# Single fp32 projections in a three-block transformer kernel, with its output's transfers first and another order in some quads

## The chip, the cores and the metric

The kernel runs as one program on one core of a Trainium2 chip. The metric is the device time of one execution in microseconds (us). The time before is the median of three runs, 882.66 us (881.51 to 885.08).

## The reference

Four batches of 256 rows of width 256 pass three blocks: cross-attention to a context of 4096 rows per batch (16 heads of 16), a causal linear attention with exponential features, and a gated feed-forward of width 768 with integer weights. Cut to what matters:

```python
# block 1, per batch: x is 256x256, ctx is 4096x256
Q = layernorm(x) @ Wq.T + bq
K = ctx @ Wk.T + bk
V = ctx @ Wv.T + bv
x = x + softmax(Q K^T / 4, per head) V @ Wh.T + bh
# block 2: q, k, v = layernorm(x) @ Wqkv + bqkv; q and k are scaled to length 1 by head,
# feat = exp(clip(proj * sqrt_2s - s, -20, 20)) * weight; causal sums of feat_q . feat_k v
x = x + (causal linear attention) @ Wout + bout
# block 3
h = silu(layernorm(x) @ wg.T / 127) * (layernorm(x) @ wu.T / 127)
x = x + h @ wd.T / 127
```

Everything is fp32. K and V of 4 x 4096 context rows are the largest projections.

## The kernel before

**Tiling.** A batch's context is cut into 8 chunks of 512 rows, so there are 32 chunks, `q = 8 b + p`. A chunk has 16 steps; a step is one tile of 128 context rows and one group of 4 heads. A step has a score product (4 matmuls into `ps_s`, `score`, L855), an exponential on ScalarE (ACT, L1281, 128x1024, into one of 5 `probs` buffers) and a value product (4 matmuls into `ps_o`, `value_product`, L843; each takes a group of 32 columns of the array). `ps_s` has two buffers, so the score product of step n waits for the exponential of step n-2.

**Number formats.** A matmul of fp32 operands stands as two MATMUL records in the trace for each one that the program issues; one of fp32r operands stands as one. Keys are projected (`project`, L652) as three fp32r matmuls, high x high, low x high, high x low; so are values (`project_values`, L697). The parts are cut on VectorE (DVE): `cut` (L1356, L1358) copies the high part and subtracts it for the low one. `split_ctx` does so for each chunk of the context (`ctx_raw` to `ctx_hi`, `ctx_lo`), the preamble for `wk` and `wv`, stage "ln2T" for the input of the feed-forward, whose gate and up products (`gu0` to `gu5`, L802) take two fp32r matmuls each. The value products are plain fp32 in both kernels, the score products fp32r.

**Work beside the steps.** In chunk q the projections of later chunks are woven in: the values of chunk q+1 at steps 3 and 5 (a "pair", two row tiles of 256 columns, two parts of the contraction each), the keys of chunk q+2 at steps 9 and 13 (512 columns, two parts of the contraction). The tables `AT` and `HEAD_AT` say at which step of a batch (0 to 127) each stage of the batch before (its "tail": "o", "on", "yT", "wh", ... "down") and of the next one (its "head") is placed. "o" copies the attention's sums from `ps_o`, the SP queue writes them to `oscr` (four DMAs, L412) and reads them back regrouped (two DMAs, L501), "on" (DVE) scales them to `y`, and "yT" (PE) transposes `y`.

**Order on PE.** Each engine runs its instructions in the order written. PE goes by quads, 4 steps. In the quads of the stages "feat" and "A" (36 in all, batches 1 to 3) it goes two scores, slots, two values, twice. In all others: two scores, four values (of the four steps before), two scores, then the slots (projections and stages) of the four steps. 36 quads of the whole program hold no stage at all, 25 of them in batch 0, which has no tail.

**Order on SP.** The DMA queue of SP also waits in order. Per chunk it issues the three stacking DMAs of the next chunk's keys (L455), the next load of context (L436) and the writes of keys (L443). At the first chunk of batches 1 to 3, `load_x`, `write_output` and `regroup_output` stand behind the stacking DMAs.

**After batch 3** a last tail with its own code runs alone, in which each of six `last_gates` and `last_down` takes turns with `cut` on DVE.

## Time and profile before

| | us |
|---|---|
| median of three runs | 882.66 |
| the profiled execution | 883.44 |
| its span, first to last instruction | 881.7 |
| PE (TensorE matmul) busy | 822.9 |
| ACT busy | 542.9 |
| DVE busy | 421.3 |

The profile is of one execution. Its span is 1.7 us short of its own time; the rest lies around the program's instructions. PE is the busiest engine, but busy time of PE overstates: matmuls are pipelined and a record of 256 columns lasts 283 ns where the next one starts 118 ns later. Durations on the path are therefore read from the starts of successive records or from the chain of waits, which counts each moment once.

### The profile page before, as it was taken

What the parts mean: (1) busy time and instruction counts of PE and PEld (TensorE: products, weight loads), DVE (VectorE), ACT (ScalarE), POOL (GpSimd) and SP (SyncE); (2) the same over time, 40 slices, a digit from 0 to 9 for tenths busy, and PEclk for the clock granted to TensorE, in tenths of its full rate; (3) what the DMA queues carried; (4) which work ended last, traced back from release to release, by engine and by line L of the source; (5) the groups of instructions that cost most, each with busy time, mean ns of one, the idle gap of its engine ahead of it and who ended that gap; (6) DMA issues with size and microseconds to landing.
All of it is one profiled execution on the core that took longest, in us unless ns stands there. A gap on an engine that the chain in (4) does not pass through costs nothing.

```text
span 881.7 us, 20397 instructions
## 1 busy us (share of the span) xinstructions
PE 822.9 (93%) x8739; PEld 564.8 (64%) x8739; DVE 421.3 (48%) x720; ACT 542.9 (62%) x598; POOL 51.2 (6%) x84
## 2 busy tenths in 40 slices
PE   6899999998999999997999999999899999989775
PEld 5666666665666666775666666767566666647654
DVE  7433236443644447533654445553474434402655
ACT  2478887775577665756467766676457667681231
POOL 1054000000000000000000000000000000000110
PEclk9899999999999999999899999999899999999998
DMA  7477754656343345237443334544614334202000
GB/s 234 177 247 248 239 181 168 204 167 181 121 156 133 132 160 194 97 120 197 140 145 144 145 111 134 171 150 150 180 67 173 106 123 151 97 1 61 1 1 16
DMA packets 64137, 123.95 MB, mean 141 GB/s; under 512 B 23144, under 2 KB 35048, under 8 KB 60520
## 3 DMA queue, kind: packets, MB, share of 16 engines
q1 hardware_dynamic: 61768, 117.92, 39.8%
q0 software_dynamic: 1984, 4.40, 1.9%
q8 instruction: 71, 1.16, 0.5%
q10 hardware_dynamic: 288, 0.26, 0.1%
q14 instruction: 26, 0.21, 0.1%
HBM read 80.09 MB, written 40.37 MB: 137 GB/s over the span
## 4 chain that ended last, share of the span: by engine, by line
PE 72%; DVE 9%; DMA 7%; issue 4%; SPq 3%; ACT 2%; DVEq 1%; POOL 1%; POOLq 0%; ACTq 0%
PE ps_o L843 22%; PE ps_s L855 15%; PE ps_pa L652 9%; PE ps_pa L697 9%; PE ps_pa L790 2%; PE ps_pa L802 2%; DMA oscr<-qk 2%; DMA feat<-oscr 2%; PE ps_pa L815 2%; PE ps_pa L727 2%; PE ps_pa L781 1%; PE ps_pa L767 1%; DMA feat<-o2scr 1%; ACT probs L1281 1%; SPq L412 1%
## 5 line engine op out<-in xcount | busy, mean ns | idle before, releaser
L1281 ACT ACTIVATE probs<-ps_s 128x1024 f32<-128x1024 f32 x512 | 497.9, 1023 | 246.2 <-PE ps_s L855 240.1
L843 PE MATMUL ps_o<-probs,values 128*17 128x256 f32 x4096 | 252.9, 381 | 0.0
L855 PEld LDWEIGHTS ps_s<-qstack,kstack 64*128 64x128 f32 x2048 | 139.5, 185 | 100.7 <-ACT probs L1281 52.2
L855 PE MATMUL ps_s<-qstack,kstack 64*128 64x256 f32 x2048 | 193.6, 307 | 6.3 <-ACT probs L1281 6.3
L843 PEld LDWEIGHTS ps_o<-probs,values 128*17 128x17 f32 x4096 | 103.4, 97 | 97.0 <-issue 6.9
L1370 DVE TENSOR_SCALAR kparts<-ps_pa,b_heads 128x512 fp32r<-128x512 f32 x64 | 48.0, 751 | 115.0 <-PE ps_pa L652 114.9
L1387 DVE TENSOR_TENSOR values<-ps_pa,bv_pair 128x512 f32<-128x512 f32 x64 | 44.2, 690 | 90.3 <-PE ps_pa L697 90.0
L697 PE MATMUL ps_pa<-wv_hi,ctx_hi 128*128 128x256 f32 x256 | 79.4, 310 | 3.0 <-DVE wv_lo L1358 2.2
L697 PE MATMUL ps_pa<-wv_lo,ctx_hi 128*128 128x256 f32 x256 | 72.4, 283 | 0.0
L697 PE MATMUL ps_pa<-wv_hi,ctx_lo 128*128 128x256 f32 x256 | 72.4, 283 | 0.0
L652 PE MATMUL ps_pa<-ctx_hi,wk_hi 128*128 128x512 f32 x128 | 57.5, 449 | 0.0
L697 PEld LDWEIGHTS ps_pa<-wv_hi,ctx_hi 128*128 128x128 f32 x256 | 48.6, 190 | 11.3 <-issue 2.6
L652 PE MATMUL ps_pa<-ctx_lo,wk_hi 128*128 128x512 f32 x128 | 51.6, 403 | 0.0
L652 PE MATMUL ps_pa<-ctx_hi,wk_lo 128*128 128x512 f32 x128 | 51.5, 402 | 0.0
L1372 DVE SCALAR_TENSOR_TENSOR kparts<-ps_pa,b_heads,kparts 128x512 fp32r<-128x512 f32 x64 | 48.1, 751 | 5.0
L697 PEld LDWEIGHTS ps_pa<-wv_hi,ctx_lo 128*128 128x128 f32 x256 | 48.8, 191 | 1.1 <-issue 0.7
L697 PEld LDWEIGHTS ps_pa<-wv_lo,ctx_hi 128*128 128x128 f32 x256 | 48.8, 190 | 0.0
L1358 DVE TENSOR_TENSOR ctx_lo<-ctx_raw,ctx_hi 128x1024 fp32r<-128x1024 f32 x32 | 39.2, 1226 | 2.4
L1585 DVE TENSOR_TENSOR amat<-ps_pa,causal 128x768 f32<-128x768 f32 x24 | 22.9, 956 | 20.8 <-PE ps_pa L790 20.8
L1593 DVE TENSOR_TENSOR amat<-kfeat,ps_pa 128x256 f32<-128x256 f32 x18 | 7.6, 421 | 49.1 <-ACT kfeat L1264 48.9
L652 PEld LDWEIGHTS ps_pa<-ctx_hi,wk_hi 128*128 128x128 f32 x128 | 24.6, 192 | 8.5 <-issue 0.6
L1170 POOL TENSOR_TENSOR rstd<-veps,half_power 128x2 f32<-128x2 f32 x10 | 6.9, 692 | 392.2 <-DVE veps L1400 392.2
(277 smaller groups left out, 781.0 us busy)
## 6 DMA issues: line engine op xcount, KB each, us to landing
kstack<-kscr SPq DMA_DIRECT2D x96, 512.0 KB, 5.4
kscr<-kparts SPq DMA_DIRECT2D x64, 512.0 KB, 2.7
ctx_raw<-ctxT SPq DMA_DIRECT2D x32, 512.0 KB, 6.8
qstack<-qscr SPq DMA_DIRECT2D x12, 256.0 KB, 3.3
qscr<-qparts SPq DMA_DIRECT2D x4, 512.0 KB, 4.6
oscr<-qk SPq DMA_DIRECT2D x14, 128.0 KB, 5.5
o2scr<-qk SPq DMA_DIRECT2D x12, 128.0 KB, 2.4
feat<-oscr SPq DMA_DIRECT2D x8, 136.0 KB, 3.8
```

Source lines behind the costliest of these rows:

```text
L652: last = mm(bank[:, :], w[:, k, j * P:(j + 1) * P], a[:, k, :], start=(k == 0 and n == 0), stop=(k == CI - 1 and n == 2))
L697: last = mm(ps_p[:, t * D:(t + 1) * D], a[:, k, rows], w[:, k, :], start=(t == 0 and k == 0 and n == 0), stop=(k == CI - 1 and n == 2), sk ...
L727: last = mm(bank[:, t * n:(t + 1) * n], xT[:, k, t * P:(t + 1) * P], w[:, k, col:col + n], start=k == 0, stop=k == CI - 1)
L790: last = mm(bank[:, e * 512 + at:e * 512 + at + S - first], kfeat[rows64, f % 2, n % 2, first:first + P], feat[rows64, f % 2, n % 2, 0, fi ...
L843: last = mm(ps_o[32 * j:32 * j + DH + 1, g * S:(g + 1) * S], values[par][:, i, head_of_step(g, j), :], prob[:, j * S:(j + 1) * S], start=b ...
L855: last = mm(ps_s[s % 2][:, j * S:(j + 1) * S], kstack[par][rows, u, i * P:(i + 1) * P], queries[rows, u, :], start=True, stop=True)
L1281: nc.scalar.activation(probs[n % AHEAD][:, :], ps_s[n % 2][:, :], ACT.Exp, scale=float(DH) ** -0.5).then_inc(fast["exp_done"], 1)
L1358: return v.tensor_tensor(lo, src, hi.bitcast(FP32), ALU.subtract)
L1370: v.tensor_scalar(kparts[:, 0, j, :], bank[:, :], bias, None, ALU.add)
L1372: v.scalar_tensor_tensor(kparts[:, 1, j, :], bank[:, :], bias, kparts[:, 0, j, :].bitcast(FP32), ALU.add, ALU.subtract).then_inc(c["k_out" ...
L1387: v.tensor_tensor(values[q % 2][:, 2 * pair:2 * pair + 2, :, 0:DH].rearrange("p t h d -> p (t h) d"), ps_p[:, :].rearrange("p (n d) -> p n ...
L1585: last = v.tensor_tensor(amat[:, n % 2 * 2:n % 2 * 2 + 2, :], bank[:, :].rearrange("p (e k) -> p e k", e=2)[:, :, 0:3 * P], causal[:, :].u ...
```

## The change

- Keys and values are projected with one plain fp32 matmul in the place of three fp32r ones, from the context as it lands. `cut` and `split_ctx` are gone from the fast path. Three chunk buffers form a ring: `load_chunk` waits for the values of the chunk three before to be projected.
- The gate and up products take one plain fp32 matmul in the place of two fp32r ones (`xnT`); so do those of the last tail, where the down products take one in the place of two fp32r ones and lose their `cut`.
- At the start of a batch SP issues `load_x`, `write_output` and `regroup_output` ahead of the stacking DMAs. "on" moves from step 9 to 8, and its check of the denominators runs behind the signal that `y` is there.
- In quads without stages the order is two scores, three values, two scores, one value, slots.

```diff
@@ tables
-SPLIT_SLOT = 15
+RING = 3
-AT = {"o": 1, "on": 9, "yT": 12, ...
+AT = {"o": 1, "on": 8, "yT": 12, ...
@@ SP
+            def load_chunk(q):
+                if q >= RING:
+                    sp.wait_ge(fast["v_proj"], (q - RING + 1) * PAIRS)
+                sp.dma_start(chunks[q % RING][:, :, :], chunk_of(q // NCH, q % NCH * CH)
+                             ).then_inc(fast["chunk_in"][q % RING], 16)
...
-                    if q + 1 < B * NCH:
-                        stack_keys(fast, q + 1, 1 - p % 2, (fast["scores"], q * STEPS) if q else None)
                     if p == 0 and b:
                         load_x(fast, b - 1,
                                *([(fast["operand"], fast.at("operand", tail_of(b - 2), "down"))] if b > 1 else []))
                         write_output(fast, tail_of(b - 1))
                         regroup_output(fast, b - 1)
+                    if q + 1 < B * NCH:
+                        stack_keys(fast, q + 1, 1 - p % 2, (fast["scores"], q * STEPS) if q else None)
                     if q + 3 < B * NCH:
-                        load_ctx(fast, NCH, q + 3)
+                        load_chunk(q + 3)
@@ PE, keys (project)
-                    k = part
-                    for n, (w, a) in enumerate(((wk[0], hi), (wk[1], hi), (wk[0], lo))):
-                        last = mm(bank[:, :], w[:, k, j * P:(j + 1) * P], a[:, k, :],
-                                  start=(k == 0 and n == 0), stop=(k == CI - 1 and n == 2))
+                    last = mm(bank[:, :], wk_sb[:, part, j * P:(j + 1) * P], chunk[:, part, :],
+                              start=part == 0, stop=part == CI - 1)
@@ PE, values (project_values)
-                        for n, (a, w) in enumerate(((hi, wv[0]), (lo, wv[0]), (hi, wv[1]))):
-                            last = mm(ps_p[:, t * D:(t + 1) * D], a[:, k, rows], w[:, k, :],
-                                      start=(t == 0 and k == 0 and n == 0), stop=(k == CI - 1 and n == 2),
-                                      skip_group_check=True)
+                        last = mm(ps_p[:, t * D:(t + 1) * D], chunks[q % RING][:, k, rows], wv_sb[:, k, :],
+                                  start=t + k == 0, stop=k == CI - 1, skip_group_check=True)
@@ PE, gate and up (the last tail's alike)
-                    for i, w in enumerate((wg_r, wu_r)):
+                    for i, w in enumerate((wg_sb, wu_sb)):
                         for k in range(CI):
-                            for part in range(2):
-                                last = mm(bank[:, i * S:(i + 1) * S], w[:, k, n * P:(n + 1) * P],
-                                          x_parts[part][:, k, :], start=k + part == 0, stop=k + part == CI)
+                            last = mm(bank[:, i * S:(i + 1) * S], w[:, k, n * P:(n + 1) * P], xnT[:, k, :],
+                                      start=k == 0, stop=k == CI - 1)
@@ PE, before the first projection of values
-            pe.wait_ge(setup_dve, 3)
+            pe.wait_ge(wv_in, 16)
@@ PE, quads that are not those of "feat" and "A"
-                            values_up_to(n)
+                            if any(stages_of(b, p * STEPS + s + t) for t in range(QUAD)):
+                                values_up_to(n)
+                            else:
+                                values_up_to(n - 1)
                             for t in (2, 3):
                                 fast_scores(b, q, s + t)
+                            values_up_to(n)
@@ DVE
-                if s == SPLIT_SLOT and q + 3 < B * NCH:
-                    split_ctx(fast, q + 3, 1 - p % 2)
...
-                    check_rows()
+                    dve.drain()
                     for t in range(ST):
                         last = scaled_rows(t)
+                    last.then_inc(c["operand"], 1)
+                    check_rows()
+                    return
@@ DVE, the last tail
-                v.scalar_tensor_tensor(hid[:, k, :], gate_e[:, k % 2, :], 1.0, hid[:, k, :], ALU.add, ALU.mult)
-                dve.drain()
-                if k >= HALF // 2:
-                    dve.wait_ge(*product_of(f"gu{HB - 1}"))
-                cut(last_part(k, 0), last_part(k, 1), hid[:, k, :]).then_inc(last_vector, 1)
+                v.scalar_tensor_tensor(hid[:, k, :], gate_e[:, k % 2, :], 1.0, hid[:, k, :], ALU.add, ALU.mult
+                                       ).then_inc(last_vector, 1)
```

How the instructions stand on PE, in a quad of batch 0 that projects keys. `x8` is two steps' scores, `x16` four steps' values. Before; the three rows of L652 stand twice in the program:

```order
134 L855 MATMUL ps_s<-qstack,kstack 128x256 x8
135 L843 MATMUL ps_o<-probs,values 17x256 x16
136 L855 MATMUL ps_s<-qstack,kstack 128x256 x8
137 L652 MATMUL ps_pa<-ctx_hi,wk_hi 128x512
138 L652 MATMUL ps_pa<-ctx_hi,wk_lo 128x512
139 L652 MATMUL ps_pa<-ctx_lo,wk_hi 128x512
```

The same place after:

```order
47 L848 MATMUL ps_s<-qstack,kstack 128x256 x8
48 L836 MATMUL ps_o<-probs,values 17x256 x12
49 L848 MATMUL ps_s<-qstack,kstack 128x256 x8
50 L836 MATMUL ps_o<-probs,values 17x256 x4
51 L650 MATMUL ps_pa<-ctx,wk_sb 128x512 x2
```

The second pair of scores stands one value step earlier, a block of one value step has come between it and the projection, and six matmuls of the projection are two.

On SP, at the first chunk of batch 1, before:

```order
46 L443 DMA kscr<-kparts 128x2x512 x2
47 L455 DMA kstack<-kscr 32x4096 x3
48 L462 DMA xs<-x 128x2x256
49 L412 DMA oscr<-qk 128x1x256 x4
50 L501 DMA feat<-oscr 128x17x16 x2
51 L436 DMA ctx_raw<-ctxT 128x2x512
```

and after:

```order
46 L444 DMA kscr<-kparts 128x2x512 x2
47 L463 DMA xs<-x 128x2x256
48 L404 DMA oscr<-qk 128x1x256 x4
49 L502 DMA feat<-oscr 128x17x16 x2
50 L456 DMA kstack<-kscr 32x4096 x3
51 L438 DMA ctx<-ctxT 128x2x512
```

The three stacking DMAs now stand behind the way of the output through `oscr`, and the load of context behind them as before.

## Rows read from the trace of the kernel before

**Rows 1.** The page's busy times, and waits of ACT and PE for each other.

```profile
PE 822.9 (93%) x8739; PEld 564.8 (64%) x8739; DVE 421.3 (48%) x720; ACT 542.9 (62%) x598; POOL 51.2 (6%) x84
...
ACT probs L1281 <- PE ps_s L855: 240.1, 228, 21.3
PE ps_s L855 <- ACT probs L1281: 6.3, 11, 1.2
```

**Rows 2.** Chain of waits, batch 0: start us, us, what; x counts records.

```profile
82.65 1.85 PE ps_o L843 x32
84.50 0.66 PE ps_s L855 x8
85.16 1.59 PE ps_pa L652 x6
86.75 0.71 PE ps_s L855 x8
87.47 1.85 PE ps_o L843 x32
...
96.43 0.68 PE ps_s L855 x8
```

**Rows 3.** Chain of waits: blocks of 12 fp32r and of plain fp32 records.

```profile
94.81 1.62 PE ps_pa L697 x12
...
153.60 1.92 PE ps_pa L746 x8
...
227.69 1.91 PE ps_pa L767 x4
...
231.03 1.72 PE ps_pa L767 x4
```

**Rows 4.** Groups by line and shape, PE: ... xcount | busy us, mean ns | idle before.

```profile
L767 PE MATMUL ps_pa<-wqkv_sb,xT 128*128 128x512 f32 x24 | 11.6, 605 | 0.0
```

**Rows 5.** Chain of waits, blocks of two steps' values.

```profile
301.93 0.99 PE ps_o L843 x16
```

**Rows 6.** Timeline of ACT, exponentials: start us, us, engine line op, shapes, [idle before].

```profile
84.97 1.94 ACT L1281 ACTIVATE probs<-ps_s 128x1024 f32<-128x1024 f32 x2 [0.59 <-PE ps_s L855]
87.23 1.94 ACT L1281 ACTIVATE probs<-ps_s 128x1024 f32<-128x1024 f32 x2 [0.32 <-PE ps_s L855]
```

**Rows 7.** Chain of waits, the gate and up products of one block.

```profile
368.13 0.96 PE ps_pa L802 x8
```

**Rows 8.** Chain of waits, start of batch 1.

```profile
193.89 2.67 DMA kscr<-kparts
...
198.99 0.68 SPq L412
...
201.71 4.64 DMA oscr<-qk
...
206.78 4.73 DMA feat<-oscr
```

**Rows 9.** Timeline there, DVE and PE, [idle before <-releaser]; waits of PE.

```profile
192.18 0.80 PE L855 MATMUL ps_s<-qstack,kstack 64*128 64x256 f32 x8
...
195.86 1.23 DVE L1534 COPY qk<-ps_o 128x1024 f32<-128x1024 f32 x1
...
212.76 1.02 DVE L1431 TENSOR_TENSOR y<-feat,rden 128x256 f32<-128x256 f32 x2
213.84 0.66 PE L719 MATMUL ps_pa<-ident,y 128*128 128x128 f32 x4 [3.88 <-DVE y L1431]
...
PE ps_pa L719 <- DVE y L1431: 12.5, 3, 4.5
```

**Rows 10.** Stretches: bounds, us, busy of PE, PEld, DVE, ACT, POOL (x), PEclk, DMA.

```profile
214.00:218.00 4.00, 4.00 (x15) 3.23 (x15) 2.12 (x4) 0.00 (x0) 0.00 (x0) 0.63 0.32 125
419.00:423.00 4.00, 4.00 (x12) 3.15 (x11) 1.78 (x3) 0.00 (x0) 0.00 (x0) 0.50 0.06 23
624.00:628.00 4.00, 4.00 (x12) 3.24 (x12) 1.44 (x2) 0.00 (x0) 0.00 (x0) 0.50 0.22 84
...
sum 120.00, PE 112.85 PEld 79.93 DVE 62.48 ACT 79.24 POOL 3.46; mean PE 18.81 PEld 13.32 DVE 10.41 ACT 13.21 POOL 0.58
```

**Rows 11.** Timeline, preamble: the first projection of values.

```profile
25.34 0.58 PE L697 MATMUL ps_pa<-wv_hi,ctx_hi 128*128 128x256 f32 x1 [2.16 <-DVE wv_lo L1358]
```

**Rows 12.** Chain of waits, the last tail's feed-forward.

```profile
859.75 0.69 DVE x_hi L1356
...
861.27 1.22 PE ps_s L1016 x8
...
874.47 0.42 DVE y L1804
```

More of the change, by code:

```diff
@@ L678, in project_keys @@
                 for part in range(CI):
-                    project(fast, ("k", j, part), q, q % 2, keys_bank(q, j))
+                    project(fast, ("k", j, part), chunks[q % RING], keys_bank(q, j))
             def project_values(q, pair):
@@ L1023, in last_down @@
                 for t in range(ST):
-                    for part in range(2):
-                        last = mm((ps_p, ps_a)[t][:, 0:D], last_part(k, part)[:, t * P:(t + 1) * P], wd_r[:, k, :],
-                                  start=k + part == 0, stop=k + part == HB)
+                    last = mm((ps_p, ps_a)[t][:, 0:D], hid[:, k, t * P:(t + 1) * P], wd_sb[:, k, :],
+                              start=k == 0, stop=k == HB - 1)
                     if k == HB - 1:
@@ L1111, in _ @@
                         project_free(c, unit, 0, 0)
[L1112 removed]
+                        project(c, unit, chunks[0])
                 with pe.Fori(0, B) as b:
```

103 lines of the change are left out of this document (41 added, 62 removed).

## The prediction

> **What bounds the kernel now.** I read the busy times first, then who waits for whom. PE is busy 93% of the span, ACT 62%, DVE 48%. ACT waits 240.1 us for score products; PE waits 6.3 us for ACT [rows 1]. So PE sets the pace. Since PE's busy time hides pipelining, I then followed the chain of waits through one quad: scores 0.71, values 1.85, scores 0.67, projection about 1.6, together 4.82 us from one block of values (82.65) to the next (87.47), PE following on PE without a gap [rows 2]. ACT's four exponentials take 2 x 1.94 us of such a quad and idle for the rest (0.59, 0.32) [rows 6]. Any time that a PE block gains or loses shows in full, as long as a quad's PE work stays above about 4 us. Where does PE stand still? At the start of batches 1 to 3 it waits 12.5 us for `y` [rows 9]; elsewhere little.
>
> **Projections of keys and values.** The question is what one plain fp32 matmul costs beside three fp32r ones. The trace has both in the same position, behind a block of scores. A plain fp32 matmul appears as two records: the program issues 12 of L767 in three tails and the trace has 24 [rows 4]. Four such records of 512 columns take 1.72 us when they follow other full-array work, 0.43 each, and 1.91 behind scores; eight of 256 columns take 1.92 behind scores (0.2 us for the change of block, 0.215 for each) [rows 3]. A key projection is two matmuls of 512 columns, so four records: 1.91 us, where six fp32r records take 1.59 [rows 2]. A value projection is four matmuls of 256 columns, so eight records: 1.92 against 1.62 for twelve [rows 3]. There are 64 of each: 64 x 0.32 + 64 x 0.30 = **+39.7 us**. In short, two passes twice as slow cost four units of array time, and three fp32r matmuls three. I allow 37 to 42, since some projections stand behind each other. The work taken off DVE (1.9 us for each of 32 chunks) lies beside PE and is worth nothing here, apart from the start of a batch, below.
>
> The Trainium skill ("Perfetto Trace Analysis", Engine Utilization) halves TensorE's peak for FP32_LOW_HIGH, to 153.6 G elements/s. This trace agrees for one record (128 x 512 in 0.43 us is 152 G/s), but shows two records to a matmul. If that were the whole price of an fp32 matmul, a projection would be cheaper than now; that is a rival below.
>
> **Gate and up products.** A block is eight fp32r records now, 0.96 us [rows 7]; it becomes four fp32 matmuls, eight records at 0.215 = 1.72. Eighteen blocks in three tails, + 0.76 each: **+14 us**, 11 to 14, as DVE and ACT wait for some of them and PE for these.
>
> **The quads without stages.** One block of four value steps costs 1.85 us [rows 2], two blocks of two cost 2 x 0.99 = 1.98 [rows 5]. So another block costs 0.13. The order S2 V3 S2 V1 has one block more, in 36 quads. In addition the second pair of scores comes at 0.67 + 1.42 = 2.09 us after the first, its second half at 2.4, and needs the second exponential, which ends 0.55 + 1.94 = 2.5 after the first pair's start: a wait of 0.1. Together 0.13 to 0.25 each, 36 x 0.2 = **+7 us** (2 to 9). I see nothing to gain: earlier scores feed ACT earlier, but ACT is not what ends the quad.
>
> **Output's transfers first.** Batch 1's first quad starts at 192.18 [rows 9]. There the chain goes: keys written (landed 196.56), three stacking issues, `xs`, then `oscr` from 198.99, its last landing 4.64 us after its issue ended, the read back 4.73, DVE, and PE at 213.84 after 3.88 us of idleness [rows 8, 9]. "o" itself starts only at 195.86, behind DVE's cut of a chunk. After the change "o" can start when the value block of that quad is done, at about 195.0 (192.2 + 0.7 + 1.85, and the signal), end at 196.3, and SP has nothing ahead of it: `oscr` issued by 198.9 (four issues of 0.65). With the slow landings of before, 4.64 and 4.73 and 0.4 of issue between, the rows are there at 208.7; with 1.4 us for the reciprocal and the scaling, `y` is ready at 210.1. PE reaches "yT" after three quads and most of a fourth: 192.2 + 3 x 5.15 + 3.2 = 210.8. So even the slow case fits, barely; without 1.5 MB of stacking in front I expect shorter landings. The idleness goes: -12.5. With it goes what the clock costs behind it: 4 us at a granted clock of 0.63, and 4 us each at 0.50 after the other two (0.50 is the level of 1.2 GHz), while PE had been idle for 3.9 to 4.5 us before [rows 9, 10]. 4 x (0.37 + 0.5 + 0.5) = 5.5. Together **-18 us**, -10 if part of the wait stays. The price: the stacking DMAs of the next chunk's keys start at about 203 in place of 196.6 and need 1.7 us of issues and some 5 to land: 210, while PE wants them after four quads, not before 213. Behind them the load of context and the writing of keys wait on SP; neither is late by this. "on" at step 8 holds DVE until the rows land, ahead of the keys that come out at step 9; by about 206 in the normal case these are not yet projected (quad three ends near 207.6). That costs nothing, and up to 2 us a batch with slow landings.
>
> **Small ones.** In the preamble PE waits 2.16 us for the cut of `wv` [rows 11]; most is then waited for the shift's DMA: **-1** (0 to -2). In the last tail, six turns from 859.75 to 874.47 are paced by DVE at 1.71 us [rows 12]. Without cuts the first copy ends 0.8 us sooner, but PE then has 6 x 1.72 + 6 x 0.86 = 15.5 us of fp32 work in a row: it ends near 876.4, **+2** (0 to +3). Around stages "wout" and "ln2T" PE idles 120 - 112.85 = 7 us in six stretches of 20 us (two in each of batches 1 to 3, from 325, 530 and 735) (the sum in [rows 10]); these waits are for DMA and DVE, and a slower PE in front covers some: **-3** (0 to -6).
>
> **Sum.** Against the profiled span: 881.7 + 39.7 + 14 + 7 - 18 - 1 + 2 - 3 = 922.4; with 1.7 around it 924.1. That execution lay 0.8 above the median of the runs, so I give **923.3 us**, 4.6% slower than 882.66. All terms at their low ends give 37 + 11 + 2 - 18 - 2 + 0 - 6 = +24, 907; at their high ends 42 + 14 + 9 - 10 + 0 + 3 + 0 = +58, 941.
>
> **Rivals.**
> 1. *A plain fp32 matmul costs one record.* Then a projection is 0.86 + 0.2 us, against 1.6: 128 x -0.54 = -69, the gates -0.1 x 18 = -2, the rest +7 - 18 - 1 - 3 = -15, the last tail -5; 882.7 - 91 = about **792 us**, faster. Against it: 24 records for 12 matmuls. The quad would be 4.5 us and still longer than ACT's 4. Chance 3%.
> 2. *PE is less of a bound than it looks.* The 0.2 us between blocks of different shape are 0.8 us of each quad, and with plain fp32 in both values and projection the change between these might be cheap; or releases from DVE that come sooner shorten the blocks. If 0.3 us go in each of 128 quads, 38 us of the sum are gone: 923.3 - 38.4 = **about 885 us**, within 0.5% or a little off. For it: I cannot see what the 0.2 are made of. Against it: behind other fp32r scores the plain fp32 block L767 pays the same 0.2 as L652 [rows 2, 3]. Chance 5%; beyond it, down to 870 by the same mechanism, 3%.
> 3. *The stall stays.* If the two hops take over 10.5 us, or the late stacking DMAs stop PE at the second chunk, the -18 is lost: **941 us**. It decides once `y` is later than 210.8. For it: barely fits with the old landings. Chance 9%.
> 4. *The forecast's own mechanism*, 907 to 941: chance 80%.
>
> **How the numbers follow.** The likeliest is the forecast, 923.3. The range 906 to 941 holds it and most of rival 3, some 86%, cut from the ends by what the sizes of unknown terms may miss, to a little over 80%. A measurement tells 0.5% from no change, 878.2 to 887.1. Slower by more: 0.80 + 0.09 + 0.02 of rival 2's first 5%, 0.91. Within: its other 0.03. Faster: rival 1 and the rest of rival 2, 0.03 + 0.03 = 0.06.
>
> **What would show it.** Right: the chain has key blocks of 4 records at 1.9 us and value blocks of 8 at 1.9, gate blocks of 8 at 1.7; quads without stages take 5.3 to 5.4 us, the others that project 5.1; PE does not wait for `y` at "yT" and the granted clock stays at 1.00 there; DVE is busy some 65 us less and nobody gains by it. Wrong: fewer records per plain matmul, blocks of less than 1.7 us, quads near 4.8, or PE waiting for exponentials or for stacked keys.

## The result

The changed kernel takes **923.88 us** (median of 4 runs, 923.14 to 924.18), the kernel before 882.71 beside it (881.51 to 885.08, 4 runs): ratio **1.046**, 95% interval 1.044 to 1.048. It is slower, and the time lies 0.6 us from the forecast of 923.3. The profiled execution took 924.18, its span is 922.5. The experiments below ran on other chips of the same kind, where the kernel before had medians of 883.3 to 886.5; each is compared with runs of before on its own chip, and traces are compared quad by quad. A few executions of the experiments and of before beside them were far longer than the rest (931 to 2578 us); medians, ratios and numbers of runs leave them out.

The page of after: busy times, shares of the chain that ended last, and the transfers of the output (KB each, median us from issue to landing).

```profile
PE 886.2 (96%) x8355; PEld 545.6 (59%) x8355; DVE 355.9 (39%) x637; ACT 542.3 (59%) x598; POOL 50.2 (5%) x84
...
PE 88%; DVE 4%; issue 3%; DMA 2%; ACT 1%; SPq 1%; POOL 0%; DVEq 0%; ACTq 0%; POOLq 0%
...
oscr<-qk SPq DMA_DIRECT2D x14, 128.0 KB, 2.6
...
feat<-oscr SPq DMA_DIRECT2D x8, 136.0 KB, 3.3
```

PE is busy 63 us longer than in [rows 1], DVE 65 less, and nearly nine tenths of the chain lie on PE. The group of ACT's waits for scores, which answers to the second row of [rows 1]:

```profile
ACT probs L1276 <- PE ps_s L848: 260.7, 199, 19.9
```

ACT waits 20 us longer for PE than before. The bound has not moved; it has become heavier.

The chain of waits in batch 0 (start us, us, what; x counts records), for comparison with [rows 2] and [rows 3]. L836 are the values' products, L848 scores, L692 the projection of values, L650 that of keys:

```profile
84.34 0.67 PE ps_s L848 x8
85.01 1.42 PE ps_o L836 x24
86.43 0.89 PE ps_s L848 x8
87.32 0.56 PE ps_o L836 x8
87.87 1.92 PE ps_pa L692 x8
89.80 0.67 PE ps_s L848 x8
...
93.32 1.91 PE ps_pa L650 x4
```

A projection is four records of 512 columns in 1.91 us, or eight of 256 in 1.92, as forecast from [rows 3]. The quad takes 89.80 - 84.34 = 5.46 us, against 4.82. The new order is there too, S2 V3 S2 V1, and its second pair of scores takes 0.89 where the first takes 0.67. The weight loads (PEld, the loading of a matmul's stationary operand, which runs beside PE) show why, in the brackets with idle time and releaser:

```profile
86.36 0.30 PEld L848 LDWEIGHTS ps_s<-qstack,kstack 64*128 64x128 f32 x4 [0.42 <-issue]
86.81 0.30 PEld L848 LDWEIGHTS ps_s<-qstack,kstack 64*128 64x128 f32 x4 [0.16 <-ACT probs L1276]
```

The second score of that pair waits for an exponential, and ACT was running without a pause since the quad's first score (timeline of ACT):

```profile
84.82 4.02 ACT L1276 ACTIVATE probs<-ps_s 128x1024 f32<-128x1024 f32 x4 [1.43 <-PE ps_s L848]
```

The start of batch 1, which answers to [rows 8] and [rows 9]: issues on SP's queue, then the scaling on DVE, then PE's transposes of `y` (now L713).

```profile
212.91 1.38 SPq L463 DMA_DIRECT2D xs<-x  x1
214.70 2.58 SPq L404 DMA_DIRECT2D oscr<-qk  x4
219.12 1.69 SPq L502 DMA_DIRECT2D feat<-oscr  x2
220.91 2.76 SPq L456 DMA_DIRECT2D kstack<-kscr  x3
...
223.96 1.05 DVE L1420 TENSOR_TENSOR y<-feat,rden 128x256 f32<-128x256 f32 x2
...
229.63 0.66 PE L713 MATMUL ps_pa<-ident,y 128*128 128x128 f32 x4
...
229.00:233.00 4.00, 4.00 (x26) 2.78 (x23) 1.57 (x3) 1.94 (x2) 0.00 (x0) 1.00 0.55 209
```

`y` is ready 4.6 us before PE takes it, the last row (a stretch: us, busy PE, PEld, DVE, ACT, POOL, then the granted clock) has the clock at 1.00 where [rows 10] had 0.63, and no wait of PE for `y` is left in these three places. The stacking, issued last, is not late for PE either: its three issues end at 223.7, they land in 5.4 us (median), and PE wants the keys at 233.7, when the next chunk's first quad starts; it waits for none.

### Where the 41 us are

Taking the start of every 16th score record as the start of a quad gives 128 quads in each trace, 32 a batch, which I count from 0. The differences of the span, sorted:

| part | quads | us |
|---|---|---|
| projections | +0.28 to +0.33 for each of 125, about 0.31 | +39 |
| gate and up | 18 blocks, 0.96 to 1.72 or 1.73 | +13.6 |
| order | 34 quads at +0.33; two without projections at -0.43 | +10.4 |
| starts of batches | 12.52, 13.92, 13.33 to 7.22 each, without the projection's 0.31 | -19.0 |
| preamble | first scores 29.48 to 27.51, then 2.5 lost in quad 0 to the clock | +0.6 |
| last tail | 92.63 to 93.98 behind the last quad's start | +1.35 |
| covered waits | some ten quads that grow by less than their projection | about -5 |

Rounded as they are, the rows add up to +41; the span goes from 881.7 to 922.5, +40.7. This is one trace of each kernel. Three places vary between traces of kernels whose code there is the same: quad 0 of batch 0 (6.27 to 8.89), quad 23 of batches 1 to 3, and the last tail (92.6 in before, 91.4 to 94.0 in five experiments that leave it as it was). The rest of the document asks whether these are causes or only places.

### The profile page after: what moved, and what is told of

Its sections match the earlier page's. It is cut to its first block, busy times and chain, and to the rows that moved or that the text cites. A ratio compares the mean times of both kernels' runs of the same rounds, so it can differ in the third digit from the quotient of the medians.

```text
span 922.5 us, 19499 instructions
## 1 busy us (share of the span) xinstructions
PE 886.2 (96%) x8355; PEld 545.6 (59%) x8355; DVE 355.9 (39%) x637; ACT 542.3 (59%) x598; POOL 50.2 (5%) x84
## 4 chain that ended last, share of the span: by engine, by line
PE 88%; DVE 4%; issue 3%; DMA 2%; ACT 1%; SPq 1%; POOL 0%; DVEq 0%; ACTq 0%; POOLq 0%
PE ps_o L836 25%; PE ps_s L848 18%; PE ps_pa L692 13%; PE ps_pa L650 12%; PE ps_pa L795 4%; PE ps_pa L784 2%; PE ps_pa L721 2%; PE ps_pa L808 2%; PE ps_pa L775 1%; PE ps_pa L761 1%; ACT probs L1276 1%; PE ps_s L1012 1%; PE ps_pa L788 1%; DMA feat<-o2scr 1%; DMA o2scr<-qk 1%
## 5 line engine op out<-in xcount | busy, mean ns | idle before, releaser
L836 PE MATMUL ps_o<-probs,values 128*17 128x256 f32 x4096 | 259.7, 381 | 0.0
L848 PEld LDWEIGHTS ps_s<-qstack,kstack 64*128 64x128 f32 x2048 | 139.5, 185 | 124.5 <-issue 72.0
L848 PE MATMUL ps_s<-qstack,kstack 64*128 64x256 f32 x2048 | 198.7, 308 | 5.4 <-ACT probs L1276 4.6
L836 PEld LDWEIGHTS ps_o<-probs,values 128*17 128x17 f32 x4096 | 99.7, 97 | 105.5 <-ACT probs L1276 18.3
L692 PE MATMUL ps_pa<-wv_sb,ctx 128*128 128x256 f32 x512 | 129.2, 396 | 0.4
L650 PE MATMUL ps_pa<-ctx,wk_sb 128*128 128x512 f32 x256 | 125.3, 613 | 0.0
L692 PEld LDWEIGHTS ps_pa<-wv_sb,ctx 128*128 128x128 f32 x512 | 95.2, 193 | 25.9 <-issue 11.4
L650 PEld LDWEIGHTS ps_pa<-ctx,wk_sb 128*128 128x128 f32 x256 | 45.2, 192 | 42.5 <-issue 39.1
L1573 DVE TENSOR_SCALAR feat<-ps_pa,clip_most,clip_least 128x1024 f32<-128x1024 f32 x12 | 16.1, 1344 | 24.1 <-PE ps_pa L775 24.1
L1202 POOL TENSOR_TENSOR kfeat<-feat,feat_weight 128x512 f32<-128x512 f32 x12 | 12.5, 1040 | 226.6 <-ACT feat L1253 226.6
L784 PE MATMUL ps_pa<-feat,kfeat 64*128 64x256 f32 (+1 forms) x192 | 21.2, 337 | 0.9
L795 PE MATMUL ps_pa<-xnT,wg_sb 128*128 128x256 f32 x72 | 19.6, 395 | 1.3 <-DVE amat L1585 1.3
L784 PEld LDWEIGHTS ps_pa<-feat,kfeat 64*128 64x128 f32 x192 | 17.6, 185 | 4.0 <-issue 3.6
L1253 ACT ACTIVATE feat<-feat,node_neg 128x1024 f32<-128x1024 f32 x12 | 13.8, 1149 | 9.4 <-DVE feat L1573 9.4
```

The lines of the kernel that those rows point to most:

```text
L650: last = mm(bank[:, :], wk_sb[:, part, j * P:(j + 1) * P], chunk[:, part, :], start=part == 0, stop=part == CI - 1)
L692: last = mm(ps_p[:, t * D:(t + 1) * D], chunks[q % RING][:, k, rows], wv_sb[:, k, :], start=t + k == 0, stop=k == CI - 1, skip_group_check ...
L784: last = mm(bank[:, e * 512 + at:e * 512 + at + S - first], kfeat[rows64, f % 2, n % 2, first:first + P], feat[rows64, f % 2, n % 2, 0, fi ...
L795: last = mm(bank[:, i * S:(i + 1) * S], w[:, k, n * P:(n + 1) * P], xnT[:, k, :], start=k == 0, stop=k == CI - 1)
L836: last = mm(ps_o[32 * j:32 * j + DH + 1, g * S:(g + 1) * S], values[par][:, i, head_of_step(g, j), :], prob[:, j * S:(j + 1) * S], start=b ...
L848: last = mm(ps_s[s % 2][:, j * S:(j + 1) * S], kstack[par][rows, u, i * P:(i + 1) * P], queries[rows, u, :], start=True, stop=True)
```

## The experiments

### The output's transfers first, alone

```diff
-                    if q + 1 < B * NCH:
-                        stack_keys(fast, q + 1, 1 - p % 2, (fast["scores"], q * STEPS) if q else None)
                     if p == 0 and b:
...
                         regroup_output(fast, b - 1)
+                    if q + 1 < B * NCH:
+                        stack_keys(fast, q + 1, 1 - p % 2, (fast["scores"], q * STEPS) if q else None)
...
-AT = {"o": 1, "on": 9,
+AT = {"o": 1, "on": 8,
...
-                    check_rows()
+                    dve.drain()
                     for t in range(ST):
                         last = scaled_rows(t)
+                    last.then_inc(c["operand"], 1)
+                    check_rows()
+                    return
```

> The kernel before with the start of a batch alone changed: the output's transfers ahead of the stacking DMAs, 'on' at step 8, its check behind the signal. Theory (the stall and the slow clock behind it go, whatever the projections cost): the quad with 'yT' takes 6.9 us in the place of 12.5 to 13.9, three times, so 18 to 20 us less, 863 to 865 us; PE does not wait for y. Rival A (the stall went after the change because slower quads in front of 'yT' gave the transfers time): three quads are 0.9 us shorter here than in the changed kernel, where y was ready 4.6 us before PE asked for it, so this rival would need y to be 3.7 us later because of DVE's cut of a chunk; it gives an idle stretch of 1 us or more before 'yT' and 868 us or above.

Measured: 871.87 us (4 runs), ratio 0.983, interval 0.976 to 0.991; the median is 12.4 us below that of before on the same chip, the ratio says 15. The theory had 18 to 20. The three quads with "yT" fall from 12.52, 13.92, 13.33 to 7.03, 8.22, 7.38: -17.1 us, and PE waits nowhere for `y`, so the idle stretch of rival A isn't there, though its 868 us is exceeded. All other quads stay within 0.05, apart from quad 0 of batch 0 (+2.5) and quad 23 of batches 1 to 3, which vary from trace to trace, and two near the end of batch 3 (quads 26 and 30, +0.35 and +1.6). In quad 30 the same 32 records of values that took 1.92 before took 3.41, at a granted clock of 0.50. The one run at 864.01 had a mean granted clock of 0.991, the three others 0.983. So this part of the change is a gain by itself: in the three quads worth what was forecast, in the total 12 to 15 us, and the rest of the change costs more than 50 us.

The 8.22 of batch 2 holds a small loss that the prediction named. The timeline there (the writing of keys on DVE, L1370, and the next key projection on PE, L652):

```profile
411.56 0.75 DVE L1370 TENSOR_SCALAR kparts<-ps_pa,b_heads 128x512 fp32r<-128x512 f32 x1
...
413.25 0.48 PE L652 MATMUL ps_pa<-ctx_hi,wk_hi 128*128 128x512 f32 x1 [1.04 <-issue]
```

"on" at step 8 holds DVE until the rows land; the finished keys wait behind it and the check, and PE stands for 1.04 us until they are written, 0.1 us before it goes on (412.40 + 0.75 in that timeline).

### The queue alone

```diff
-                    if q + 1 < B * NCH:
-                        stack_keys(fast, q + 1, 1 - p % 2, (fast["scores"], q * STEPS) if q else None)
                     if p == 0 and b:
...
                         regroup_output(fast, b - 1)
+                    if q + 1 < B * NCH:
+                        stack_keys(fast, q + 1, 1 - p % 2, (fast["scores"], q * STEPS) if q else None)
```

"on" stays at 9 and the check of the denominators ahead of `y`.

> The kernel before with the order of SP's queue alone changed (xs, o and the output's two transfers ahead of the stacking of keys). 'on' stays at step 9, and the check of the denominators stays ahead of y. Theory: the queue's order by itself takes the stall away. The quad with yT falls from 12.5, 13.9 and 13.3 us to about 7.0 each, no wait of PE for y, total 881.7 - 18 = about 864 of span. Because 'on' is not moved, the keys of the third batch start come out in time and its quad is 7.0, not the 8.2 of the kernel with all three edits. Rival: the queue alone leaves y too late, since the check (some 0.8 us) stands ahead of it and the wait for the rows starts a step later; then PE still waits 1 to 4 us for y each time and the total is 868 to 878.

Measured: 868.49 (3 runs), ratio 0.978 (0.975 to 0.982), 17 us less than before on that chip (885.64). The quads take 7.80, 7.88, 7.88, -16.2 us; PE still waits for `y`, 0.8 to 0.9 us each time:

```profile
212.14 0.66 PE L719 MATMUL ps_pa<-ident,y 128*128 128x128 f32 x4 [0.78 <-DVE y L1431]
```

The rival was right that the wait exists, though it had 1 to 4 us; the gain of 17 us is near the theory's 18. (The time itself falls into the rival's 868 to 878, since before was slower on this chip.) The queue's order gives 16 of the 18 to 19 us of these quads. In the last kernel below, with `y` ahead of the check and "on" still at 9, no wait for `y` is left and the three quads are 1.5 us shorter in sum, so "on" at 8 isn't needed.

### The same stall, filled and not shortened

```diff
+                if c is fast and name == "yT":
+                    pe.wait_ge(c["operand"], c.at("operand", clock, "o"))
+                    warm(ps_a, 20)
                 pe.wait_ge(c["operand"], c.ready(...))
```

> The kernel before with 20 idle transposes of 128 columns (40 records, some 4.4 us) that PE runs in place of idling while it waits for y at the starts of batches 1 to 3; nothing else is changed. Theory: of the 19 us that the output's earlier transfers gained, 12.5 were idleness and the rest the clock behind it. The idleness here is filled but not shortened, so it stays; the granted clock behind it stays at 1.00, and the three quads fall from 12.5, 13.9 and 13.3 us to 10.9 to 12 us, in all 5 to 6.5 us less: span about 876. Rival: the clock falls there for another reason (what the stage's own work is), then it falls in this kernel too and the time is 882, or up to 1.5 more where the idle products outlast the wait.

(`warm` multiplies the identity by itself; nobody reads the product.) Measured: 883.25 (10 runs), ratio 0.998 (0.996 to 1.000), span 880.9, where the theory had 876. The three quads fall to 11.55, 11.46, 11.46: 5.3 us less. The timeline and the stretch behind it, batch 1:

```profile
211.33 4.73 PE L825 MATMUL ps_pa<-ident 128*128 128x128 f32 x40
215.94 0.66 PE L719 MATMUL ps_pa<-ident,y 128*128 128x128 f32 x4
...
217.00:221.00 4.00, 4.00 (x37) 2.90 (x38) 3.11 (x5) 0.81 (x1) 0.00 (x0) 1.00 0.17 65
```

A quad without stall takes 7.03. It grows by 4.4 to 4.5 here, by the idle products and nothing else. So before, of 39.8 - 3 x 7.03 = 18.7 us, 12.5 were idleness and 6.2 the lower clock that followed it. The prediction had put 5.5 to the clock. That PE's idleness, not the stage's own work, brings the clock down in this place is shown: the same stage behind busy work ran at 1.00 in all three starts. The Trainium skill ("TensorE: Matmul & The Clock Gate", Part 1: The HAM clock gate) states that a monitor in the chip sets PE's clock by how busy PE has been. The traces agree: 0.63 and 0.50 behind idleness [rows 10], 1.00 here. But the fall is not certain, as the next experiment shows. The span fell by 0.8 and not by 5.3: quad 23 of batch 2 took 10.48 against 8.28 (PE waits 2.05 us in place of 1.07 for an input from DVE, L1479, and its next eight records take 3.22 for 1.99, at a clock of 0.59 in 544 to 548), quad 0 of batch 0 took 1.2 more and the last tail 0.65. In time this kernel is hardly to be told from before.

### The order, alone

```diff
-                            values_up_to(n)
+                            if any(stages_of(b, p * STEPS + s + t) for t in range(QUAD)):
+                                values_up_to(n)
+                            else:
+                                values_up_to(n - 1)
                             for t in (2, 3):
                                 fast_scores(b, q, s + t)
+                            values_up_to(n)
```

> The kernel before with the order S2 V3 S2 V1 in the 36 quads without stages, nothing else. Theory (another block costs 0.13 us and the second score of the second pair waits 0.2 us for the exponential before it): each of 34 quads that project takes 5.15 in the place of 4.82, +11.2; the two last ones, where no projection stands, gain 1.4 together; 892 to 893 us. Rival B (the block alone, 0.13, as priced from two value blocks, and the rest of the 0.33 seen in the changed kernel belongs to plain fp32 behind plain fp32): 4.95 a quad, 886 to 888 us. Rival C (the order was made for longer projections and gains with short ones): 880 or less.

Measured: 890.16 (10 runs), ratio 1.0075 (1.005 to 1.010). The chain of one quad, fp32r projections:

```profile
86.31 0.67 PE ps_s L855 x8
86.97 1.42 PE ps_o L843 x24
88.39 0.88 PE ps_s L855 x7
...
89.83 1.59 PE ps_pa L652 x6
91.43 0.67 PE ps_s L855 x8
```

5.12 to 5.15 us for 4.79 to 4.87 before: +0.32 on the mean, about the same as under the plain fp32 projections. The total rises by only 6 to 7 us, where the theory had 892 to 893. The three quads with "yT" are 4.4 us shorter in this trace. PE's waits for `y` account for 1.1 of that: 11.4 us for 12.5, since quad 1 of each batch grew by 0.31 ahead of them. The other 3.3 are the clock, most of it at the start of batch 2:

```profile
427.15 0.66 PE L719 MATMUL ps_pa<-ident,y 128*128 128x128 f32 x4 [3.60 <-DVE y L1435]
...
428.00:432.00 4.00, 4.00 (x34) 2.96 (x36) 3.15 (x5) 0.60 (x1) 0.00 (x0) 1.00 0.19 74
```

Behind 3.60 us of idleness the clock is 1.00 here, and the quad takes 10.61; behind 3.88 us it was 0.63 [rows 10]. With the old order the same is seen once: in the formats alone, below, the third stall is 3.4 us and the clock behind it 1.00. So the order's cost depends on the other part of the change by about 1 us: in the changed kernel no stall is left to eat into.

### What the 0.33 are made of

```diff
-                nc.scalar.activation(probs[n % AHEAD][:, :], ps_s[n % 2][:, :], ACT.Exp,
+                cols = 768 if 2 * STEPS <= n < BS - STEPS else GH * S
+                nc.scalar.activation(probs[n % AHEAD][:, 0:cols], ps_s[n % 2][:, 0:cols], ACT.Exp,
```

> The changed kernel with exponentials over 768 of the 1024 columns in the steps 32 to 112 of batch 0; the last quarter of the columns is left out of the exponential there, all else is as before. An exponential falls from 0.97 to some 0.76 us. Theory: in quads without stages the second pair of scores waits 0.22 us for the second exponential, and this is the part of the new order's price that is not the change of block: the second pair falls from 0.89 to 0.67 us and the quads in question from 5.44 to 5.22; 20 quads, some 4 us less. Rival (the 0.22 are the change of block itself): the quads stay at 5.44.

Measured: 923.75, one run; before had 883.3 on that chip. The chain:

```profile
84.15 0.67 PE ps_s L848 x8
...
86.24 0.67 PE ps_s L848 x8
...
89.39 0.67 PE ps_s L848 x8
```

The second pair is back at 0.67 and the quads fall from 5.44 to 5.22 or 5.24, in just the part where the exponentials were shortened: 15 quads without stages, -3.3 us. So 0.22 of the 0.33 are a wait for ACT, 0.12 another block. The span is only 0.5 us below the changed kernel's, since the first scores came 1.5 us later and the last tail took 2.8 more in this trace. The Trainium skill ("TensorEngine Tiling (Array Packing)", Key Properties) states that a change of tiling mode drains TensorE. The trace agrees in kind: scores stand as 64*128, values and projections with 128 rows, and another block between two pairs of scores costs 0.12 here. The page gives no size, and no run here separates the drain from what else a change of block may cost.

### The changed kernel in the old order

```diff
-                            if any(stages_of(b, p * STEPS + s + t) for t in range(QUAD)):
-                                values_up_to(n)
-                            else:
-                                values_up_to(n - 1)
+                            values_up_to(n)
```

> The changed kernel with the old order S2 V4 S2 in the quads without stages. Theory: minus 0.33 in 34 quads, plus 1.4 in the two last: 10 us less, 913 to 915 us; quads that project at 5.12 to 5.14. Rival B (as in the run before: plain fp32 blocks next to each other): the gain is 0.33 here and 0.13 there.

Measured: 918.75 (4 runs), ratio 1.038 (1.031 to 1.044), where the theory had 913 to 915. Quads fall from 5.44 to 5.10 and the span by 6.2; rival B is out, with 0.34 here and 0.32 in the run before. It would have been more: in the last chunk, where nothing is projected, quads 28 to 30 took 4.14, 6.48 and 7.42 in place of 3.71, 4.39 and 5.79. The timeline and a stretch there:

```profile
808.13 0.50 PE L848 MATMUL ps_s<-qstack,kstack 64*128 64x256 f32 x4 [0.88 <-ACT probs L1273]
809.04 0.50 PE L848 MATMUL ps_s<-qstack,kstack 64*128 64x256 f32 x4 [0.41 <-ACT probs L1273]
809.47 3.58 PE L836 MATMUL ps_o<-probs,values 128*17 128x256 f32 x32
...
810.00:813.00 3.00, 3.00 (x34) 0.92 (x26) 0.00 (x0) 1.02 (x1) 0.00 (x0) 0.52 0.00 0
```

The same 32 records that take 1.92 elsewhere took 3.58 at a granted clock of 0.52, after PE had stood 1.3 us for ACT. The kernel before waits there in the same way and kept 1.00 in its trace; in the first experiment the same place ran at 0.50 one quad later. So the two quads without projections are those where the new order does good: it puts three values' steps into that wait.

### The formats alone

The changed kernel with the three other edits undone: the old order (as above), and

```diff
-AT = {"o": 1, "on": 8,
+AT = {"o": 1, "on": 9,
...
+                    if q + 1 < B * NCH:
+                        stack_keys(fast, q + 1, 1 - p % 2, (fast["scores"], q * STEPS) if q else None)
                     if p == 0 and b:
...
                         regroup_output(fast, b - 1)
-                    if q + 1 < B * NCH:
-                        stack_keys(fast, q + 1, 1 - p % 2, (fast["scores"], q * STEPS) if q else None)
...
-                    dve.drain()
+                    check_rows()
                     for t in range(ST):
                         last = scaled_rows(t)
-                    last.then_inc(c["operand"], 1)
-                    check_rows()
-                    return
```

> The changed kernel's number formats alone (single plain fp32 projections, gates and last tail, contexts as they land), with the old order, the old place of the output's transfers, 'on' at 9 and the check ahead. Theory (PE's time counts in full): projections +39, gates +13, last tail +1, preamble +1 (a low clock in the first quad), waits covered -4: 932 to 934 us if the stall at the start of batches stays as it was. DVE has no cuts now, so 'o' starts 0.9 us sooner and PE comes 0.9 us later: the stall should shrink by up to 1.8 us a batch, 927 to 934. Rival (the costs hide each other, the parts are not additive): under 920.

Measured: 930.36 (4 runs), ratio 1.051 (1.046 to 1.057): +46 on its chip, as expected. Quads take 5.10 for 4.82, the quads with "yT" 14.39, 13.24 and 10.72, and PE waits for `y` as before:

```profile
PE ps_pa L713 <- DVE y L1417: 11.1, 3, 4.4
```

Taking the cuts of chunks off DVE did not remove the stall. The prices add up: 39 + 13.6 + 1.35 + 0.6, less some 5 of covered waits and 2.4 of a somewhat shorter stall (39.8 to 38.35, with three projections in it), are 47. The trace itself is of the slowest run (933.37, span +49.9 on before's); quad 23 of batches 1 and 2 and the last tail are longer in it. The stall of batch 2 is 3.2 us with a clock of 0.50 behind it, that of batch 3 is 3.4 us with 1.00.

### DVE's cuts kept as idle work

```diff
+                if s == STEPS - 1 and q + 3 < B * NCH:
+                    dve.drain()
+                    v.tensor_copy(idle_hi[:, :, :], idle_src[:, :, :])
+                    dve.drain()
+                    v.tensor_tensor(idle_lo[:, :, :], idle_src[:, :, :], idle_hi[:, :, :].bitcast(FP32), ALU.subtract)
```

> The changed kernel with DVE's cutting of chunks put back as idle work: a copy to fp32r and a subtraction over 128 x 1024 elements for each chunk at its step 15, on a tile that nobody reads. Theory (the work taken off DVE lies beside PE and is worth nothing): 924, plus 0 to 2 us where the copy stands ahead of something that PE waits for; the ratio to before is 1.045 to 1.049. At the starts of batches 'o' comes 0.7 to 0.9 us later and that is covered by the 4.6 us to spare. Rival (the freed DVE hid 5 us or more of the price, so that formats alone would cost more than 40): 929 or more.

Measured: 926.93 (4 runs), ratio 1.051 (1.045 to 1.057, which holds the changed kernel's 1.046 too), span 923.2. Most quads are the same to 0.01. Some take 0.17 more, quad 24 of batches 1 and 2 8.45 and 8.86 for 7.86; in all 3.8 us, most of it offset in that trace by quad 0 of batch 0 and quad 23 of batch 2, which vary anyway. So by the quads DVE's cuts were worth some 4 us, more than the nothing that was forecast; the times alone can't tell this from nothing. About half of it lies in quads that I had listed under covered waits. In quad 24 (8.27 before, 7.86 after, 8.45 and 8.86 here) this speaks for a release by DVE that came earlier, not for PE that came later.

### How far the old order lets a quad fall

The opposite direction, to test what would have happened if plain fp32 had been cheap. This kernel leaves out two of the three products of each projection:

```diff
-                    for n, (w, a) in enumerate(((wk[0], hi), (wk[1], hi), (wk[0], lo))):
+                    for n, (w, a) in enumerate(((wk[0], hi),)):
...
-                        for n, (a, w) in enumerate(((hi, wv[0]), (lo, wv[0]), (hi, wv[1]))):
+                        for n, (a, w) in enumerate(((hi, wv[0]),)):
```

> The kernel before with one fp32r matmul of three in each projection; the products with the low parts of context and weights are left out of the computation, all else is as before. A key block is 2 records and a value block 4. Theory (PE's blocks set the pace until ACT's exponentials do): a projection falls from 1.6 to 0.66 us, and a quad from 4.8 to 3.87 by PE alone, but ACT needs 4 x 0.97 = 3.9 us a quad and the waits between blocks come on top, so quads without stages stop at 4.1 to 4.4. Per quad 0.4 to 0.7 less in some 36 quads, up to 0.93 in the quads with stages, in sum 70 to 100 us less: 782 to 812. Rival (half of the price of a projection is the change of block, not its records): the quads fall by less than 0.3 and the total stays over 840.

Measured: 849.01, one run, 37 us less than before on that chip. The expectation (782 to 812) fails; the rival's total (over 840) and its small fall of the quads came true, but not its reason. A projection is 0.66 us, and yet quads without stages that follow one another take 4.82 us on the mean (4.73 to 4.91), exactly what they took before. (Those right behind a longer quad take 4.14; their first pair has no exponential to wait for.) The timeline of PE from one quad's second pair of scores to the next one's:

```profile
82.98 0.74 PE L855 MATMUL ps_s<-qstack,kstack 64*128 64x256 f32 x8
83.65 0.73 PE L652 MATMUL ps_pa<-ctx_hi,wk_hi 128*128 128x512 f32 x2
84.60 0.50 PE L855 MATMUL ps_s<-qstack,kstack 64*128 64x256 f32 x4 [0.22 <-ACT probs L1281]
85.52 0.50 PE L855 MATMUL ps_s<-qstack,kstack 64*128 64x256 f32 x4 [0.41 <-ACT probs L1281]
85.95 1.92 PE L843 MATMUL ps_o<-probs,values 128*17 128x256 f32 x32
87.80 0.74 PE L855 MATMUL ps_s<-qstack,kstack 64*128 64x256 f32 x8
```

The scores at 82.98 are followed by the projection and then by the next quad's first pair, which needs the exponentials of the pair at 82.98. From there to the second exponential's end and the last score (85.52) are 2.54 us, though the work between them is down to 0.66; then that score (0.43) and four steps of values (1.85) follow: 4.82. ACT is not busy all the time (0.3 and 0.6 us of idleness a quad), nor is PE; the bound is the round from PE to ACT and back, which the old order closes once a quad. The total also suffers from quad 23 of batches 1 to 3 (11.7, 12.4 and 10.6 us for 7.7, 8.3 and 7.8): in batch 1 PE reaches the stage "wout" earlier, stands 3.33 us for its input and goes on at a clock of 0.57. And the stall is still in it. Before, PE's own work (0.67 + 1.59 + 0.71 + 1.85) came to 4.82 as well: the kernel sat just where the two bounds meet, and [rows 2] shows only one of them.

The same kernel in the new order:

```diff
-                            values_up_to(n)
+                            if any(stages_of(b, p * STEPS + s + t) for t in range(QUAD)):
+                                values_up_to(n)
+                            else:
+                                values_up_to(n - 1)
                             for t in (2, 3):
                                 fast_scores(b, q, s + t)
+                            values_up_to(n)
```

> One fp32r matmul of three in each projection, as in the run of that name, and the order of two scores, three values, two scores, one value in the quads without stages; the products with the low parts are left out of the computation. That run's quads with the old order stayed at 4.82 though a projection had fallen to 0.66. Theory: the old order has a second bound, which ACT sets: the second pair of scores waits for the first two exponentials (2.54 after the quad's start) and then stand the last score's half block (0.43) and four value steps (1.85), in all 4.82, whatever the projection takes below 1.6 us. With the new order three value steps stand inside that wait, so a quad is 0.67 + 1.42 + 0.89 + 0.56 + 0.66 = 4.2: stage-less quads fall from 4.82 to 4.2 (4.1 to 4.35), the total from 847 to about 825 or 830. Rival (the 4.82 come from something else, DVE's release of the projection's bank or the exponentials' own rate): they stay over 4.6.

Measured: 840.57, one run, where the theory had 825 to 830. The chain:

```profile
82.96 0.84 PE ps_s L855 x8
83.80 0.56 PE ps_o L843 x8
84.36 0.65 PE ps_pa L652 x2
85.01 0.93 PE ps_s L855 x8
85.94 1.42 PE ps_o L843 x24
87.36 0.84 PE ps_s L855 x8
```

4.37 to 4.41 us for most quads that follow one another, for an expected 4.1 to 4.35. The mechanism is as expected, the size not quite: both pairs of scores now wait a little for ACT (0.84 and 0.93 for 0.67), where I had counted one. The two kernels together settle it: with a projection of 0.66 us the new order gains 0.44 a quad; with one of 1.6 or 1.9 us it costs 0.32 to 0.34.

### Both gains together

The kernel before with the queue's order and `y` ahead of the check, as in the first experiment, "on" at 9, and

```diff
-                            values_up_to(n)
+                            if not (b == B - 1 and p == NCH - 1 and s < 2 * QUAD) or any(stages_of(b, p * STEPS + s + t) for t in range(QUAD)):
+                                values_up_to(n)
+                            else:
+                                values_up_to(n - 1)
                             for t in (2, 3):
                                 fast_scores(b, q, s + t)
+                            values_up_to(n)
```

> The kernel before (three fp32r matmuls a projection) with the output's transfers first and y ahead of the check, 'on' left at step 9, and the order of two scores, three values, two scores, one value only in the two quads that neither project nor hold a stage (the first two of the last chunk). Theory: 17 to 19 us from the stall as in the kernel with the output first, 1 us more since 'on' no longer holds the keys back, 0.9 us from the two quads (4.65 to 4.2 and 4.82 to 4.4): span 862 to 866, ratio to before 0.977 to 0.983, faster than both kernels. Rival: with 'on' at 9 y comes late again in some batch starts, and the total is 868 or more.

Measured: **864.38** (5 runs), ratio 0.976 (0.974 to 0.979): 2.4% faster than before, and faster than the changed kernel by 6.7% (0.976 / 1.046 = 0.933, each against before on its own chip). The quads with "yT" take 7.30, 7.72, 7.08 (-17.7), the two without projections 4.21 and 4.39 for 4.65 and 4.82. From the queue alone (0.978) it can't be told with certainty. A new wait shows at two of the three starts (total, times, longest):

```profile
PE ps_s L855 <- DMA kstack<-kscr: 0.8, 2, 0.6
```

PE reaches the next chunk 0.22 and 0.57 us before its keys are stacked. The first experiment and the queue alone, with the same projections, show no such wait, and the changed kernel, whose quads are longer, shows none: moving the stacking behind the output is free there, but here it has nothing to spare.

## Why the prediction was right

**Projections, +39.7.** Right to 1 us: 1.91 and 1.92 us a block, about +0.31 for each projection. The price could be read from [rows 3] and [rows 4], since before held plain fp32 blocks of both shapes in the same place.

**Gate and up, +14.** 1.72 or 1.73 for 0.96; 13.6 in the quads.

**Order, +7.** Too small: +10.4, and quads of 5.44 where 5.3 to 5.4 were forecast. The block was right (0.13, shown as 0.12). The wait was put at 0.1 and is 0.22: the second half of a pair starts 0.21 to 0.23 behind the first, so at 2.3 us after the quad's start and not 2.4. And "I see nothing to gain" was wrong for the quads without projections, though there it is only 0.9 us. "ACT is not what ends the quad" was the step that failed: the row of ACT's idleness [rows 6] tells of ACT's load, not of the round PE to ACT to PE. The same step stands in the first paragraph of the prediction, that a block's gain or loss shows in full as long as a quad's PE work stays above about 4 us: with the work of a quad cut from 4.8 to 3.9 us the old order still held quads at 4.82, so nothing of the gain showed. The change made the blocks longer, and on that side the error had no price. PE waiting for exponentials was named as a sign of being wrong, and in this small way it did show.

**Starts of batches, -18.** -19.0 in these two traces; idleness 12.5, clock 6.2. In other traces a stall of 3.4 to 3.6 us left the clock at 1.00, so the clock's share can be up to 2.4 us a start or nothing. "Barely fits" was too careful. `oscr` and its read back landed in 2.6 and 3.3 us (median) for 5.5 and 3.8 before, so `y` had 4.6 us to spare. That the stacking behind costs nothing held in the changed kernel, not quite in the last experiment (0.8 us); "up to 2 us a batch" for "on" at 8 was seen once outside the changed kernel, as 1.0 us.

**Small ones.** The preamble's -1: the first scores came 2.0 earlier, then quad 0 lost 2.5 to the clock. Two stretches, after and then before:

```profile
32.00:36.00 4.00, 4.00 (x8) 2.48 (x8) 0.69 (x1) 0.00 (x0) 0.00 (x0) 0.50 0.00 0
...
32.00:36.00 4.00, 3.69 (x26) 3.03 (x28) 0.84 (x2) 2.09 (x3) 0.00 (x0) 1.00 0.03 8
```

Quad 0 takes 6.27 in the trace of before, and 7.51 twice, 8.81 and 8.89 in four experiments whose code is the same up to there; so this is not of the change, and no trace could foretell it. The last tail's +2 was +1.35, within what this tail varies by between traces (91.4 to 94.0 in the kernels that leave it as it was), and it is PE that paces it now, as forecast: the chain shows 0.86 and 1.73 in turn.

```profile
908.44 1.73 PE ps_s L1012 x8
910.17 0.86 PE ps_pa L1020 x4
```

The covered waits, -3, were about -5, and some 2 of it DVE's doing.

The span came out within 0.1 us of the forecast, and that much is luck: +3.4 on the order and +1.6 on the preamble stand against -1 on the stall, -2 on covered waits, -0.7 on projections, -0.4 on the gates and -0.65 on the last tail.

**The rivals.** That PE is less of a bound (885 us) fell with the quads of 5.10 in the formats alone. That the stall stays (941) fell with the output first. The one for cheap fp32 (792 us) was not met, and its price was wrong: it took PE's 4.5 us for the quad's length. By the two kernels with one product of three, the old order would have held it at 4.82, and the new one, by my estimate (0.67 + 1.42 + 0.89 + 0.56 + 1.06), at some 4.6. With a projection of 0.66, far below its 1.06, but with the stall still in it, the whole kernel took 841 to 849.

## What to carry to other kernels

Before costing an edit that makes a block shorter, follow the round from one engine to the other and back, not each engine's load: where PE's sum and the round are equal, as in these quads at 4.82, longer work shows nearly in full and shorter work shows not at all, and an order that helps on one side of that point hurts on the other. When several edits come in one change, price each apart: here -19 us, nearly all from moving seven transfers ahead of three in a queue, were buried under +60 from the rest, and moved alone they make the kernel 2% faster. Plain fp32 in place of three fp32r matmuls frees DVE, which PE hardly waited for (some 4 us), and charges PE, which sets the pace.

## What the runs showed of the hardware

A plain fp32 matmul is two records of 0.215 us per 256 columns or 0.43 per 512, an fp32r matmul is one of about 0.12 or 0.23, with the same 0.2 us for the change of block; this was expected from the trace of before. Not expected was how little the length of an idleness tells of the granted clock behind it: 1.3 us of waiting for ACT stood before 0.52 in one kernel, while the same wait left it at 1.00 in another; of the waits for `y`, 3.2 us stood before 0.50 (the formats alone, batch 2, 443.5 to 447.5), and 3.4 us (the same kernel, batch 3) and 3.6 us (the order alone, batch 2) before 1.00. Filling 4 us of idleness with products that nobody reads kept it at 1.00 at all three starts.
